# A recommendation model's pair products: pairs packed by transfers, layer 1 placed after the next tile's third group of transposes, the last tile split

**Profile.** The page is one execution under the profiler, slowest core; times in us unless marked ns, Lnnn a source line. Parts: engine busy times, 40 slices in busy tenths (PEclk is TensorE's granted clock), DMA queues, the critical chain, the costliest instruction groups (busy, mean ns, idle before and its releaser), DMA issues.

```text
span 160.9 us, 2469 instructions
## 1 busy us (share of the span) xinstructions
PE 107.0 (67%) x910; PEld 89.6 (56%) x910; DVE 73.3 (46%) x168; ACT 75.6 (47%) x168; POOL 78.0 (48%) x82
## 2 busy tenths in 40 slices
PE   5569803991004983326979973239996899979793
PEld 5458602780004773126948853118974898668782
DVE  4494045920422965002999540005573177509501
ACT  6369006730107952502996822005781489449320
POOL 4778777787745787760046677730477000000000
PEclk9968985799555799555895997555999699999999
DMA  4999994388210499510001111210011000000000
GB/s 62 252 244 235 207 257 128 126 221 218 68 50 16 145 219 257 159 49 20 2 16 44 38 53 49 58 40 0 20 49 49 20 0 0 0 4 4 0 0 1
DMA packets 7585, 13.60 MB, mean 85 GB/s; under 512 B 2463, under 2 KB 3743, under 8 KB 7575
## 3 DMA queue, kind: packets, MB, share of 16 engines
q1 hardware_dynamic: 5175, 8.54, 21.5%
q0 software_dynamic: 2400, 4.92, 11.5%
HBM read 13.46 MB, written 0.00 MB: 84 GB/s over the span
## 4 chain that ended last, share of the span: by engine, by line
PE 37%; issue 28%; DVE 16%; DMA 7%; ACT 5%; another core or an unknown queue 4%; SPq 0%; DVEq 0%
PE gram L370 12%; DVE pairs L501 7%; PE gram L336 5%; DMA raw<-in_tbl 4%; PE gram L341 4%; PE turned L356 4%; DMA idb<-in_ids_by_field 3%; PE h1p L405 3%; PE h1p L413 2%; PE h1p L406 2%; DVE onehot L523 2%; PE h1Tp L423 2%; ACT distance L637 2%; DVE lo L513 2%
## 5 line engine op out<-in xcount | busy, mean ns | idle before, releaser
L318 POOL DMA_INDIRECT rows<-in_tbl,idx x75 | 77.2, 1030 | 45.6 <-issue 20.7
L370 PE MATMUL gram<-vecT 128*59 128x52 f32 x512 | 24.2, 248 | 22.7 <-issue 22.7
L370 PEld LDWEIGHTS gram<-vecT 128*59 128x59 f32 x512 | 21.6, 163 | 26.5 <-issue 26.5
L501 DVE COPY pairs<-gram 27x112 f32<-27x112 f32 (+1 forms) x64 | 16.5, 258 | 31.6 <-PE gram L370 30.8
L523 DVE TENSOR_SCALAR onehot<-idb,rowid 125x512 fp32r<-125x512 int32 (+1 forms) x53 | 20.7, 460 | 20.5 <-DMA idb<-in_ids_by_field 11.4
L336 PE MATMUL gram<-onehot,hi 125*128 125x512 f32 (+1 forms) x64 | 20.8, 475 | 11.5 <-issue 7.5
L501 ACT COPY pairs<-gram 27x112 f32<-27x112 f32 (+1 forms) x64 | 15.2, 238 | 26.4 <-PE gram L370 25.7
L336 PEld LDWEIGHTS gram<-onehot,hi 125*128 125x128 f32 x64 | 14.3, 236 | 15.5 <-issue 7.8
L356 PE MATMUL turned<-ident,rows 128*128 128x128 f32 x75 | 11.6, 283 | 14.0 <-ACT vecT L507 13.6
L356 PEld LDWEIGHTS turned<-ident,rows 128*128 128x128 f32 x75 | 9.2, 145 | 16.3 <-issue 15.0
L507 ACT COPY vecT<-turned 128x256 f32<-128x256 f32 (+1 forms) x12 | 9.7, 806 | 17.4 <-remote 12.1
(11 more groups left out here) (73 smaller groups left out, 106.9 us busy)
## 6 DMA issues: line engine op xcount, KB each, us to landing
raw<-in_tbl SPq DMA_DIRECT2D x8, 480.0 KB
idb<-in_ids_by_field SPq DMA_DIRECT2D x8, 256.0 KB
rows<-in_tbl,idx POOLq DMA_INDIRECT x75
w1d<-in_W_top SPq DMA_DIRECT2D x2, 256.0 KB
w2s<-in_W_top SPq DMA_DIRECT2D x1, 512.0 KB
drows<-in_r_dense_features SPq DMA_DIRECT2D x1, 256.0 KB
raw<-in_tbl SPq DMA_DIRECT2D x8, 20.0 KB
b2s<-in_b_top SPq DMA_DIRECT2D x1, 128.0 KB
```

The lines of the kernel that those rows point to most:

```text
L318: pool.indirect_dma_start(rows[:, place(t, v), :], None, tables[v - 1][:, :], bass.IndirectOffsetOnAxis(ap=idx[:, t, v - 1:v], axis=0)).th ...
L370: last = nc.tensor.matmul(gram[n % 2][s * Q:s * Q + ROWS, k, 0:SIDE * SLOTS], few.rearrange("p s v -> p (s v)")[:, 0:ROWS], few[:, :, 0:SL ...
L501: last = copy(pairs[jm * Q:jm * Q + NV, 0:slots, s * Q + n * BATCH_K:s * Q + (n + 1) * BATCH_K], gram[n % 2][s * Q:s * Q + NV, :, a:a + (s ...
```

**Old kernel.**

| what | before |
|---|---|
| device time, median of 3 runs (lowest to highest) | 164.37 us (162.74 to 165.22) |
| the profiled execution: its time, its span | 162.74 us, 160.9 us |
| granted clock of PE, mean | 0.82 |
| busy: PE, DVE, ACT, POOL | 107.0, 73.3, 75.6, 78.0 us |
| transfers of loads and stores (queue q1) | 5175 packets, 8.54 MB |
| gathers (queue q0) | 2400 packets, 4.92 MB |
| chain that ended last | PE 37%, issue 28%, DVE 16%, DMA 7%, ACT 5% of the span |

**Task.**

```python
e = jnp.stack([tbl_0[ids[:, 0]], tbl_1[ids[:, 1]], ...], axis=1)       # 512 x 26 x 128
combined = jnp.concatenate([dense_features[:, None, :], sparse_features], axis=1)
interactions = jnp.einsum('bfd,bgd->bfg', combined, combined)
iu, ju = jnp.triu_indices(F, k=1)                                      # F = 27: 351 pairs
interactions_flat = interactions[:, iu, ju]
z = jnp.concatenate([dense_features, interactions_flat], axis=1)
h = jnp.concatenate([z, r_dense_features], axis=1)                     # 607 columns
h = jnp.maximum(h @ W_top1 + b_top1, 0.0)                              # 607 x 512
h = jnp.maximum(h @ W_top2 + b_top2, 0.0)                              # 512 x 256
y = h @ W_top3                                                         # 256 x 1
```

**Patch.** The pair products are copied from PSUM into a plane `z` by eight larger copies a tile in place of 32, and then packed into four chunks in place of seven: one chunk (the pairs of four "late" fields) by four ACT copies, the other three by four transfers within the chip's SBUF. Layer 1 of a tile has 15 matmuls in place of 24, and its weights are laid out on the host for the packed order, so that they come by two transfers in place of 27 and no zeroing. The dense vectors come transposed from the host. On PE the order of a tile becomes: three groups of the next tile's transposes, layer 1, the fourth group, the hidden layer's transposes, layer 2, the last group, the next tile's products. The list `FILL` (matmuls with no result that would fill PE's waits) holds zeros; the matmuls ahead of the first work go from 21 to 45. The last tile's products are split: those of the late fields come behind layer 2 of tile 2, while the others are being packed, and its transfers go over two queues. Loops of DVE and ACT are unrolled. The samples within `vecT` lie in pairs, and the host puts the output back in order.

```diff
 SHARE = 125
+RING = 28
+WARM_UP = 45
+FILL = [0, 0, 0]
+BEFORE = 6
...
+ORDER = [f + 1 for f in LATE] + [0] + [f + 1 for f in PICKED + REST]
...
+REST_GROUPS = cut(NL + 1 + NP, NV)
+LATE_GROUP = range(0, NL)
+GROUPS = ([(0, g) for g in REST_GROUPS + cut(NL + 1 + NF, NL + 1 + NP) + [LATE_GROUP]]
+          + [(t, g) for t in range(1, TILES) for g in REST_GROUPS + [LATE_GROUP]])
+NG0, NG = len(REST_GROUPS) + 2, len(REST_GROUPS) + 1
...
+ONES_ROW, ONES_CHUNK = 0, 1
+BLOCKS = [(1, 1, 4, 9), (2, 0, 9, 15), (2, 102, 21, 26), (3, 0, 15, 21)]
+CHUNK_ROWS = [Q * (NL - 1) + NV, 111, 127, 66]
+MOVES = len(BLOCKS)
+SP_LAST, ACT_LAST = [0, 3], [1, 2]
...
+        def move_block(queue, t, n):
+            c, r, j0, j1 = BLOCKS[n]
+            skip = NL if t == LAST else 0
+            queue.dma_start(packed[r:r + block_rows(j0, j1), c, :],
+                            z[j0 + 1 - skip:NV - skip, j0 - skip:j1 - skip, :]).then_inc(packed_in, 16)
...
-            def load_w1z(a, b):
-                for i in range(a, b):
-                    p = Q * (i % QUADS)
-                    sp.dma_start(w1z[p + i + 1:p + NV, i // QUADS, :],
-                                 w1[pair_row(i):pair_row(i) + NV - 1 - i, :]).then_inc(w1z_in[piece_of(i)], 16)
+            def load_w1p(n):
+                c = parts(W1_PIECES[n])
+                sp.dma_start(w1p[:, c, :], w1_packed[:, c, :]).then_inc(w1p_in[n], 16)
...
+            for t in range(TILES):
+                sp.wait_ge(z_dve, GRAMS * (t + 1))
+                sp.wait_ge(z_act, GRAMS * (t + 1))
+                if t == 0:
+                    sp.wait_ge(pads_zero, 2)
+                else:
+                    sp.wait_ge(phi_ready, t)
+                    sp.wait_ge(plo_ready, t)
+                for n in SP_LAST if t == LAST else range(len(BLOCKS)):
+                    move_block(sp, t, n)
...
-            def turn(t, g, free=True):
-                group = groups(t)[g]
-                pe.wait_ge(gathered[t % 2][g], 16 * sum(len(groups(n)[g]) for n in range(t % 2, t + 1, 2)))
-                if free:
-                    if g % 2 == 0:
-                        pe.wait_ge(vec_dve, t * EVEN + g // 2)
+            def turn(t, g):
+                n = group_no(t, g)
+                group = GROUPS[n][1]
+                pe.wait_ge(gathered[n], 16 * len(group))
+                if n >= 2:
+                    pe.wait_ge(vec_act if n % 2 else vec_dve, n // 2)
+                for k, v in enumerate(group):
+                    last = nc.tensor.transpose(turned[n % 2][:, k, :], rows[:, place(t, v), :], ident[:, :])
+                last.then_inc(turn_done, 1)
+            def stay_warm(n):
+                for k in range(n):
+                    nc.tensor.transpose(h1p[:, k % C1 * TB:(k % C1 + 1) * TB], ident[:, :], ident[:, :])
+            def copied(groups):
+                pe.wait_ge(vec_dve, (groups + 1) // 2)
+                pe.wait_ge(vec_act, groups // 2)
+            def quad(k):
+                return vecT[:, k // PAIR, :, :, k % PAIR]
+            def products(t, first=0):
+                rows_of = ROWS - first
+                for n in range(GRAMS):
+                    if t == 0:
+                        pe.wait_ge(kept, BEFORE - 1 + n)
                     else:
-                        pe.wait_ge(vec_act, t * ODD + g // 2)
-                for n, v in enumerate(group):
-                    last = nc.tensor.transpose(turned[g % 2][:, n, :], rows[:, place(t, v), :], ident[:, :])
-                last.then_inc(turn_done, 1)
-            def products(t, hidden_before):
-                pe.wait_ge(vec_dve, t * EVEN + EVEN)
-                pe.wait_ge(vec_act, t * ODD + ODD)
-                pe.wait_ge(spread, FIRST_RUNS + t * len(WHOLE_RUNS))
-                for n in range(GRAMS):
-                    if t == 0 and n < 2:
-                        pe.wait_ge(kept, BEFORE - 1 + n)
+                        pe.wait_ge(z_dve, GRAMS * (t - 1) + n + 1)
+                        pe.wait_ge(z_act, GRAMS * (t - 1) + n + 1)
                     for k in range(BATCH_K):
                         for s in range(0, QUADS, SIDE):
-                            few = vecT[:, n * BATCH_K + k, s:s + SIDE, :]
-                            last = nc.tensor.matmul(gram[n % 2][s * Q:s * Q + ROWS, k, 0:SIDE * SLOTS],
-                                                    few.rearrange("p s v -> p (s v)")[:, 0:ROWS],
-                                                    few[:, :, 0:SLOTS], start=True, stop=True)
+                            few = quad(n * BATCH_K + k)[:, s:s + SIDE, :]
+                            last = nc.tensor.matmul(gram[n][s * Q:s * Q + rows_of, k, 0:SIDE * (COLS - first)],
+                                                    few.rearrange("p s v -> p (s v)")[:, first:ROWS],
+                                                    few[:, :, first:COLS], start=True, stop=True)
                     last.then_inc(gram_done, 1)
-                    if n == 0 and hidden_before:
-                        turn_hidden(t - 1)
-            def layer1(t, turns=((), ()), acc=h1p[:, :], cols=slice(0, N1), last_hidden=False):
+            def late_products():
+                pe.wait_ge(z_dve, GRAMS * TILES)
+                pe.wait_ge(z_act, GRAMS * TILES)
+                for k in range(Q):
+                    for s in range(0, QUADS, SIDE):
+                        few = quad(k)[:, s:s + SIDE, :]
+                        last = nc.tensor.matmul(late_gram[s * Q:s * Q + ROWS, k, :],
+                                                few.rearrange("p s v -> p (s v)")[:, 0:ROWS],
+                                                few[:, :, 0:NL], start=True, stop=True)
+                last.then_inc(gram_done, 1)
...
+            def layer1(t):
+                acc, cols, chunks = h1p[:, :], slice(0, N1), range(CHUNKS)
                 pe.wait_ge(dhi_ready, t + 1)
                 pe.wait_ge(dlo_ready, t + 1)
                 if t == 0:
-                    pe.wait_ge(w1_hi, 1)
-                    pe.wait_ge(w1_lo, 1)
-                nc.tensor.matmul(acc, dhi[:, :], wdhi[:, cols], start=True, stop=False)
-                nc.tensor.matmul(acc, dhi[:, :], wdlo[:, cols], start=False, stop=False)
-                nc.tensor.matmul(acc, dlo[:, :], wdhi[:, cols], start=False, stop=False)
-                for half, chunks in enumerate((range(ZHALF), range(ZHALF, ZC))):
-                    if half == 1:
-                        for g in turns[0]:
-                            turn(t + 1, g)
-                        if last_hidden:
-                            turn_last_hidden(0)
-                    pe.wait_ge(phi_ready, t * 2 + half + 1)
-                    if t == 0:
-                        pe.wait_ge(w1_hi, 1 + len(W1_PIECES) * (half + 1) // 2)
-                        pe.wait_ge(w1_lo, 1 + len(W1_PIECES) * (half + 1) // 2)
-                    for c in chunks:
-                        k = chunk_rows(c)
-                        nc.tensor.matmul(acc, phi[0:k, c, :], wzhi[0:k, c, cols], start=False, stop=False)
-                        nc.tensor.matmul(acc, phi[0:k, c, :], wzlo[0:k, c, cols], start=False, stop=False)
-                    if half == 1:
-                        for g in turns[1]:
-                            turn(t + 1, g)
-                    pe.wait_ge(plo_ready, t * 2 + half + 1)
-                    for c in chunks:
-                        k = chunk_rows(c)
-                        last = nc.tensor.matmul(acc, plo[0:k, c, :], wzhi[0:k, c, cols],
-                                                start=False, stop=(c == ZC - 1))
-                last.then_inc(h1_done, 1)
+                    pe.wait_ge(w1_hi, 1 + len(W1_PIECES))
+                    pe.wait_ge(w1_lo, 1 + len(W1_PIECES))
+                dense_part(acc, cols)
+                pe.wait_ge(phi_ready, t + 1)
+                upper_part(acc, cols, chunks)
+                pe.wait_ge(plo_ready, t + 1)
+                rest_part(acc, cols, chunks, True).then_inc(h1_done, 1)
...
+            def last_layers():
+                cols = [slice(half * HALF, (half + 1) * HALF) for half in range(2)]
+                early, late = range(1, CHUNKS), range(0, 1)
+                pe.wait_ge(dhi_ready, TILES)
+                pe.wait_ge(dlo_ready, TILES)
+                pe.wait_ge(z_dve, GRAMS * TILES)
+                pe.wait_ge(z_act, GRAMS * TILES)
+                for half in range(2):
+                    dense_part(last_h1p[half], cols[half])
+                pe.wait_ge(phi_ready, TILES)
+                for half in range(2):
+                    upper_part(last_h1p[half], cols[half], early)
+                pe.wait_ge(plo_ready, TILES)
+                for half in range(2):
+                    rest_part(last_h1p[half], cols[half], early, False)
+                pe.wait_ge(phi_ready, TILES + 1)
+                upper_part(last_h1p[0], cols[0], late)
+                pe.wait_ge(plo_ready, TILES + 1)
```

(214 more changed lines are left out.)

325 lines of the change are left out of this document (155 added, 170 removed).

**Forecast.** The prediction took a chain over the four tiles (products, copies, layer 1, next products) to set the end. Its sum was 164.4 - 11 + 4, about 157 us, with 149 to 166 in 8 of 10 cases.

**Outcome.** The kernel now needs 8.5% more time.

The changed kernel takes 176.89 us (median of 12 runs, 174.33 to 181.94) against 163.51 us before (12 runs, 160.8 to 165.42): 1.085 times the time before, 95% interval 1.078 to 1.093. It became slower by 8.5%. This ratio leaves disturbed runs out. The profiled execution took 174.99 us and has a span of 173.2 us, 12.3 us more than before.

A forecast was written before the change was run, and what follows sets the result against it.

The forecast's parts named there:

- The products of tile 1 would end near 102 us in place of 113.5: Products of tile 1, moved behind layer 2 and the last transposes: only four gathers, some 5 us, should remain by then.
- the 11 us of gain: Chain up to the end of tile 1's products: 11 us shorter, some 3 us from copies and loads included.
- gathers and products collide: Products of tiles 0 and 1: their slow running, until 78 and 113.5 us, was taken to come from POOL's gathers.
- Some 3 us from shorter copies and lighter loads before layer 1 of tile 0: Before layer 1 of tile 0: shorter copies and lighter loads save some 3 us, counted within the 11 us.
- Tile 2's cycle would grow by some 4 us: Tile 2: packing transfers before layer 1, layers no longer overlapping products, and a lower clock add some 4 us.
- The sum put the packing at 4 us: Between copies and layer 1: packing transfers take at least 2.1 us for landing, an estimated 4 with waits and issue.
- The split last tile hides its packing, and the tail stays even: Last tile: splitting its products hides the packing transfers, so the tail neither gains nor loses time.
- The way to the other side: Tile 1's products still collide with gathers; lower clock costs two tiles 4 us more each: 169 us; slower by over 2%: 0.18.

**Why the prediction was wrong.**

The forecast was 157 us, 149 to 166, faster by over 2%; the kernel takes 176.89 us, 8.5% more than before. The main cause is the way by which the pairs get into the packed chunks: sixteen transfers, and a second set of 128 matmuls with sixteen copies in the last tile. With both left out, and nothing in their place, the kernel took 161.34 us, 0.987 times the time before, against 1.085 with them, so they cost 9.8%, some 16 us; the transfers alone account for 4.4%, some 7 us (1.042 without them). Below, a stretch lies between the ends of the products of two tiles, and the tail is what follows those of tile 3. Even with the packing left out 157 us was not reached, as the gain forecast ahead of the end of tile 1's products is missing too.

- **The products of tile 1 would end near 102 us in place of 113.5: this step failed, and with it the 11 us of gain.** They ended at 112.9 us. That gathers and products collide was right: with three waits that keep gathers out of the products, tile 0's 128 matmuls took 3.84 us in place of 34 (the kernel then took 170.9 us, as the gathers came late). The size was wrong, because the gathers' own pace was left out of the sum. POOL issued the 49th gather, the last that the ring allows before a transpose of tile 1, at 69.22 us (70.87 before), so the products of tile 0 ended at some 78 us in both kernels although they began 17.9 us earlier. The first transposes of tile 1 then let POOL go on at 83 us (82 before), and eighteen gathers of at least 1.25 us last until 106 us. At the start of tile 1's products, 98.7 us, not four but seven gathers were still being issued or to be issued, and PE ran one or two matmuls at a time (a crawl) until 109.3 us. Holding tile 0's products back by 26.5 us changed the time by about a hundredth (ratio 1.095 against 1.085).
- **Some 3 us from shorter copies and lighter loads before layer 1 of tile 0: there, but not at the end of tile 1's products.** Layer 1 of tile 0 was done 3.6 us earlier (91.8 us against 95.4). The products of tile 1, now behind layer 2 and the last group of transposes, began 1.8 us later than before (98.7 against 96.9) and ended with the gathers.
- **Tile 2's cycle would grow by some 4 us: right in size, in part by luck.** It grew from 17.7 to 22.1 us, but with the transfers and the second set left out it still took 20.4 us, so the packing transfers are the smaller part. In the kernel after:

```profile
117.36 0.63 PE L365 MATMUL turned<-ident,rows 128*128 128x128 f32 x4 [3.40 <-ACT vecT L552]
...
120.55 0.62 ACT L776 CAST phi<-packed 128x512 fp32r<-128x512 f32 x1 [3.34 <-DMA packed<-z]
...
121.22 0.80 PE L423 MATMUL h1p<-wphi,phi 123*128 123x512 f32 x1 [2.54 <-issue]
```

  PE waits 3.40 us until ACT, behind its four packing copies (1.22 us) and the copy of the picked vectors (1.18 us), has copied a group of transposes; without the transfers this wait is as long (3.39 us). Then PE waits 2.54 us until the packed chunks are rounded. The sum put the packing at 4 us, once. For tile 2's pairs it took 5.84 us from the first issue to the rounding, 3.25 us of it SP issuing four transfers in a row; PE stood 4.35 us, and tile 3's stretch grew by 1.8 us, for which the sum had nothing.
- **The split last tile hides its packing, and the tail stays even: this step failed.** From the end of tile 2's products the kernel needs 8.3 us more than before (1.8 in tile 3, 6.5 in the tail). The transfers were indeed hidden (their last packets moved before 158 us, and the second set of matmuls ran until 159.4); what hid them was work on the path. The chain of waits of the kernel after, last tile:

```profile
155.73 3.75 PE gram L410 x128
159.49 0.02 issue
159.51 0.18 ACT packed L565
...
161.04 0.52 ACT phi L776
...
162.40 0.21 PE h1p L423
162.61 0.21 PE h1p L424
```

  The 128 matmuls of 8 columns take 3.75 us, hardly less than 128 of 52 columns (3.83 us), so the split doubles the cost of the products; their copies take 1.5 us more. Without transfers and this set the tail is 12.3 us, with them 21.0, before 14.5. Layer 1 of the last tile also ran at the lower clock (granted 0.50 from 161.6 to 166.2 us): its matmuls, the last two lines above, start 0.21 us apart. With transfers and set left out they start 0.12 us apart:

```profile
151.41 0.28 PE L421 MATMUL h1p<-wphi,phi 127*128 127x256 f32 x1
151.53 0.28 PE L422 MATMUL h1p<-wplo,phi 127*128 127x256 f32 x1
```

  This is some 2.3 us over the 24 matmuls of the packed chunks. The split is no worse than none: with the last tile whole the kernel took 182.08 us (177.96 to 184.16), and in its profiled execution the part from the end of tile 2's products on took 43.2 us in place of 38.1.
- **The way to the other side, 169 us by the collision and a lower clock that costs two tiles 4 us each:** its sum does not come out of its terms. Without the 11 us and with 8 us more, 157 becomes 176 us. That this is near 176.89 is luck: layer 1 lost 1.9 us at the lower clock in tile 1 and 1.4 in tile 2, against 3.1 us for tile 0's (matmuls 0.43 us apart in place of 0.23), and 2.3 in the last tile, and the second set of products was not among the terms. Matmuls without a result that fill the waits of tiles 1 and 2 brought 175.49 us, which the spread does not tell from 176.89. With transfers and second set left out the granted clock was 1.00 in tile 3's stretch and in the tail, so there the lower clock came with the packing.

In terms of the span: -0.4 us up to tile 1's products where -11 was forecast, +4.4 where +4 was, +8.3 where 0 was; together the 12.3 us by which the spans differ.

Left open: what the gathers take from PE. That they cause the crawl is shown, by which path is not; no run separated POOL's issuing from the data in flight, and from 72 to 74.7 us PE still crawls while POOL stands and no queue moves a packet. How the 16 us would split if the second set alone were left out was not run either.

**What to carry to other kernels.**

Before a stage is shortened, look for the engine that paces what comes after it: here 75 gathers at 1.25 us or more, bound to the consumer by a ring, set the end of tile 1, and 18 us gained ahead of them were worth about nothing. A copy that is cheaper on its engine is no gain when it needs a transfer behind it on a serial chain: count the issue of each transfer, the landing and the wait of the next engine, and compare that sum with the copies it replaces (here 5.84 us, and 2.96 us with the transfers left out, against 1.8 us saved on DVE). Splitting a set of tiny matmuls so as to hide something can cost a second full set: here 128 of 8 columns took 3.75 us and 128 of 52 columns 3.83 us, so the time went by the number and not by the columns. An idle time filled in one stage says nothing of the clock in the next: look at the granted clock of every stage.

**What the runs showed of the hardware.**

The product matmuls slow down while gathers are being issued, without a wait that the profile shows: 34 (tile 0) and 37 (tile 1) go at speed, 27 to 60 in the kernel before and the other runs, and then mostly one or two follow at a time, at starts that lie some 0.70 us or a multiple of it apart (72.66, 73.36, 74.06, 74.76 us). So 25 matmuls took 29 us. It goes on 3 to 5 us after POOL finished issuing its last gather. Layer 1 of tile 0, fifteen matmuls from 86.8 to 91.8 us with gathers being issued, ran at its usual 0.23 us a matmul. Loads do not do the same: with gathers held back, 128 matmuls ran in 3.84 us while loads filled 87% of the transfer engines' time.

The Trainium skill (TensorE: Matmul & The Clock Gate, "Architectural detail: the array is 16× 32×32, not 1× 128×128") gives TensorE a queue 64 deep. 34 and 37 matmuls with their weight loads are 68 and 74 instructions, which is near that depth, but 27 to 60 matmuls are 54 to 120, so the traces do not settle that a used-up queue sets where the crawl begins. The same skill (Runtime: NRT & Kernel Launch, "Instruction fetch mechanics") says that instructions are fetched in blocks of 16 KiB and that crossing one is mostly hidden. The page of the kernel after has eight instruction packets of together 0.13 MB, which agrees in size; between 60 and 70 us, where five matmuls ran one at a time, none of them moved, so no run here ties the crawl to these blocks.

SP took 0.69 to 0.96 us to issue one packing transfer, ACT 0.82 and 1.24 us for its two.
